# Dispatch of a slot mixture: logits made once, by slot, with a running token maximum

**Profiler page.** How to read it: one execution, slowest core, us unless ns; L and a number is a source line. 1 busy time by engine, 2 the same in 40 slices (tenths; PEclk the granted TensorE clock), 3 DMA queues, 4 the chain that set the end, 5 groups by cost and what they waited for, 6 DMA issues and landing times. The chain is left out here.

```text
span 1773.6 us, 25683 instructions
## 1 busy us (share of the span) xinstructions
PE 1460.1 (82%) x7868; PEld 1117.4 (63%) x7869; DVE 817.6 (46%) x1600; ACT 583.1 (33%) x1244; POOL 532.0 (30%) x720
## 2 busy tenths in 40 slices
PE   6999999240999999995379996587778699999988
PEld 4666665240888888884246553455555487777877
DVE  3555655540323322323366652545544266666621
ACT  1333333010223223322034554233333455555410
POOL 3111210436066464101444260212211233434400
PEclk8999999555999999997679998788988899999999
DMA  2000100714033232004446541111130122322335
GB/s 77 17 17 17 33 6 13 254 50 157 22 102 123 91 119 86 24 27 118 75 84 98 88 65 39 36 30 30 55 105 24 61 78 77 105 87 80 106 100 155
DMA packets 102061, 129.88 MB, mean 73 GB/s; under 512 B 9330, under 2 KB 80434, under 8 KB 99954
## 3 DMA queue, kind: packets, MB, share of 16 engines
q1 hardware_dynamic: 94162, 95.49, 20.2%
q0 software_dynamic: 7552, 33.56, 5.8%
q10 hardware_dynamic: 288, 0.07, 0.0%
HBM read 87.15 MB, written 29.10 MB: 66 GB/s over the span
## 5 line engine op out<-in xcount | busy, mean ns | idle before, releaser
L2487 POOL TENSOR_TENSOR l1fe_w_lo<-l1f_stage,l1fe_w_hi 128x768 fp32r<-128x768 f32 x64 | 119.1, 1863 | 213.8 <-ACT l1fe_w_hi L2507 213.8
L1929 DVE TENSOR_TENSOR l0f_prod<-l0f_silu,l0f_u 128x512 f32<-128x512 f32 x78 | 53.7, 688 | 257.9 <-ACT l0f_silu L1648 254.6
L1648 ACT ACTIVATE l0f_silu<-l0f_g 128x512 f32<-128x512 f32 x78 | 46.7, 599 | 229.5 <-PE l0f_u L1673 229.5
L2622 DVE TENSOR_TENSOR l1fe_h_lo<-l1fe_prod,l1fe_h_hi 128x512 fp32r<-128x512 f32 x64 | 89.2, 1394 | 50.4 <-ACT l1fe_h_hi L2525 50.4
L434 ACT ACTIVATE l_prob<-l_score,l_nmax 128x256 f32<-128x256 f32 x128 | 59.4, 469 | 127.8 <-DVE l_nmax L629 71.2
L60 POOL TENSOR_TENSOR l_nwt<-l_rstd 128x2 f32<-128x2 f32 x48 | 9.4, 196 | 304.9 <-DVE l_rstd L92 302.4
L1581 POOL TENSOR_TENSOR l0f_w_lo<-l0f_stage,l0f_w_hi 128x2048 fp32r<-128x2048 f32 x21 | 96.5, 4594 | 1.7
L1287 DVE TENSOR_REDUCE l_nm<-l_s 128x4 f32<-128x1024 f32 x64 | 78.0, 1219 | 39.4 <-PE l_s L1170 39.4
L1671 PE MATMUL l0f_yp<-l0f_w_hi,l0f_ht_hi 128*128 x312 | 94.3, 302 | 0.2 <-ACT l0f_y L1642 0.2
L2542 PE MATMUL l1fe_y<-l1fe_w_hi,l1fe_h_hi 128*128 128x256 f32 x256 | 76.7, 300 | 17.1 <-DVE l1fe_h_lo L2622 16.1
L1673 PE MATMUL l0f_yp<-l0f_w_lo,l0f_ht_hi 128*128 x312 | 88.0, 282 | 0.0
(11 more groups left out here) (313 smaller groups left out, 3989.3 us busy)
## 6 DMA issues: line engine op xcount, KB each, us to landing
l0f_stage<-in_L_ffn_w_gate_up POOLq DMA_DIRECT2D x16, 1024.0 KB, 5.1
l0f_stage<-in_L_ffn_w_down POOLq DMA_DIRECT2D x8, 1024.0 KB, 6.2
l1f_comb<-l1fd_combt SPq DMA_DIRECT2D x16, 512.0 KB, 3.2
l1f_stage<-in_L_ffn_Wg SPq DMA_DIRECT2D x16, 512.0 KB, 4.9
l1f_stage<-in_L_ffn_Wu SPq DMA_DIRECT2D x16, 512.0 KB, 5.8
l1f_stage<-in_L_ffn_Wd SPq DMA_DIRECT2D x16, 512.0 KB, 6.6
l0f_sorted_x<-l0f_zeros SPq DMA_DIRECT2D x1, 4992.0 KB, 18.2
l0f_rows<-l0f_sorted_x SPq DMA_DIRECT2D x39, 128.0 KB, 2.1
```

Source lines behind the costliest of these rows:

```text
L2487: pool.tensor_tensor(w_lo[s][:, part], stage[s][:, part], w_hi[s][:, part].bitcast(F32), ALU.subtract).then_inc(w_lo_done, 1)
L2622: dve.tensor_tensor(h_lo[i][:], prod[i][:], h_hi[i][:].bitcast(F32), ALU.subtract)\
```

**Old kernel.**

| | us |
|---|---|
| median of 3 runs | 1779.72 |
| lowest, highest | 1776.55, 1782.31 |
| the profiled execution's own time | 1775.43 |
| its span | 1773.6 |
| PE busy in the span | 1460.1 (82%) |
| DVE busy in the span | 817.6 (46%) |
| ACT busy in the span | 583.1 (33%) |
| POOL busy in the span | 532.0 (30%) |

**Reference program.**

```python
x = _layernorm(x, norm_g, norm_b)
se = _layernorm(slot_embeds, slot_g, slot_b) * scale
logits = jnp.einsum('bnd,esd->bnes', x, se)
dispatch = jax.nn.softmax(logits, axis=1)                                        # over the tokens
combine = jax.nn.softmax(logits.reshape(x.shape[0], x.shape[1], -1), axis=-1)    # over the slots
slots = jnp.einsum('bnd,bnes->besd', x, dispatch)
...
return jnp.einsum('bns,bso->bno', combine, eout)
```

**Change tried.** The token-major logits, their maxima, their turns and their copies are gone. The slot-major logits of a batch now stay in PSUM, in four banks of 128 x 2 x 256. After the slot maximum of a bank, VectorE takes it into a running maximum over all slot tiles, `top`, and only then ScalarE takes the dispatch's exponential. At the end of the batch TensorE turns `top`, VectorE reduces it to one number a token and puts its negative on a diagonal, and TensorE adds ones x diagonal into the four banks. ScalarE takes the exponential of the shifted banks straight into the combine tile, which is stored once per batch. GpSimd adds up that tile and TensorE ends the row sums. Slots are multiplied in halves, the first half within the batch. Two batches are normalised ahead of the first, three buffers hold normalised tokens, and the loop over batches is unrolled.

```diff
-    SLOTS_CREDIT = 8
-    COMB_CREDIT = 4
-    DISP_CREDIT = 2
+    XH = 3
...
-        comb_ps = pb("combp", [P, 2, HALF])
-        disp_ps = [pb(f"dispp{i}", [P, 2, SEQ]) for i in range(2)]
+        st_ps = [pb(f"st{q}", [P, 2, SEQ]) for q in range(QUARTERS)]
...
+            def add_up(b):
+                src = comb_t[b % 2]
+                pool.wait_ge(comb_exp, QUARTERS * (b + 1))
+                pool.tensor_tensor(part4[:], src[:, 0:4, :], src[:, 4:8, :], ALU.add).then_inc(sum_step, 1)
+                pool.wait_ge(sum_step, 3 * b + 1)
+                pool.tensor_tensor(part2[:], part4[:, 0:2, :], part4[:, 2:4, :], ALU.add).then_inc(sum_step, 1)
+                pool.wait_ge(sum_step, 3 * b + 2)
+                if b >= 1:
+                    pool.wait_ge(turn_full, filled("sum", b - 1))
+                pool.tensor_tensor(part1[:], part2[:, 0, :], part2[:, 1, :], ALU.add).then_inc(sum_step, 1)
+            normalise(0)
+            normalise(1)
+            for b in range(BATCH):
+                if b + 2 < BATCH:
+                    normalise(b + 2)
+                add_up(b)
...
+            def dispatch_exp(b, q):
+                n = QUARTERS * b + q
+                i = q % 2
+                act.wait_ge(max_done, n + 1)
+                act.wait_ge(top_step, 8 * b + 2 * q + 2)
...
+            def combine_exp(b, q):
+                act.wait_ge(shifted, QUARTERS * b + q + 1)
...
+                act.activation(comb_t[b % 2][:, 2 * q:2 * q + 2, :], st_ps[q][:], ACT.Exp).then_inc(comb_exp, 1)
+            for b in range(BATCH):
+                act.wait_ge(turn_full, filled("x", b))
+                act.activation(xt_hi[b % 2][:], bank("x", b)[:].rearrange("p (k t) n -> p k (t n)", k=KD), ACT.Copy)\
+                   .then_inc(xt_hi_done, 1)
+                dispatch_exp(b, 0)
+                if b >= 1:
+                    slots_take(b - 1, 1, 0)
+                dispatch_exp(b, 1)
+                if b >= 1:
+                    slots_take(b - 1, 1, 1)
+                dispatch_take(b, 0)
+                dispatch_exp(b, 2)
+                dispatch_take(b, 1)
+                dispatch_exp(b, 3)
+                slots_take(b, 0, 0)
+                dispatch_take(b, 2)
+                slots_take(b, 0, 1)
+                dispatch_take(b, 3)
+                for q in range(QUARTERS):
+                    combine_exp(b, q)
...
+            def logits(b, q):
...
+                if b >= 1:
+                    pe.wait_ge(comb_exp, QUARTERS * (b - 1) + q + 1)
...
+            def shift(b, q):
+                if q == 0:
+                    pe.wait_ge(diag_step, 2 * (b + 1))
+                for j in range(2):
+                    ins = pe.matmul(st_ps[q][:, j, :], ones[:], diag[:].rearrange("p t n -> p (t n)"), start=False,
+                                    stop=True, skip_group_check=True)
+                ins.then_inc(shifted, 1)
+            for b in range(BATCH):
+                turn_x(b)
+                logits(b, 0)
+                if b >= 1:
+                    slots(b - 1, 1, 0)
+                logits(b, 1)
+                if b >= 1:
+                    slots(b - 1, 1, 1)
+                    add_rows(b - 1)
+                turn_dispatch(b, 0)
+                logits(b, 2)
+                turn_dispatch(b, 1)
+                logits(b, 3)
+                slots(b, 0, 0)
+                turn_dispatch(b, 2)
+                turn_top(b)
+                slots(b, 0, 1)
+                turn_dispatch(b, 3)
+                for q in range(QUARTERS):
+                    shift(b, q)
...
+            def slot_max(b, q):
...
+                dve.tensor_reduce(neg_max[q % 2][:], st_ps[q][:], AX.X, ALU.max, negate=True).then_inc(max_done, 1)
+            def token_max(b, q):
+                if q == 0 and b >= 1:
+                    dve.wait_ge(turn_full, filled("top", b - 1))
+                for j in range(2):
+                    at = 8 * b + 2 * q + j
+                    if at % 8:
+                        dve.wait_ge(top_step, at)
+                        dve.tensor_tensor(top[:], top[:], st_ps[q][:, j, :], ALU.max).then_inc(top_step, 1)
+                    else:
+                        dve.tensor_copy(top[:], st_ps[q][:, j, :]).then_inc(top_step, 1)
+            def place_top(b):
+                dve.wait_ge(turn_full, filled("top", b))
+                dve.tensor_reduce(neg_top[:], bank("top", b)[:, 0:NT, :], AX.X, ALU.max, negate=True)\
+                   .then_inc(free("top", b), 1)
...
+                for t in range(NT):
+                    dve.tensor_scalar(diag[:, t, :], ident[:], neg_top[:, t:t + 1], None, ALU.mult)\
+                       .then_inc(diag_step, 1)
-            for twice in range(2):
-                statistics(-1, 1, twice)
-                normalise(-1, 1, twice)
+            for b in range(2):
+                for twice in range(2):
+                    statistics(b, twice)
+                    normalise(b, twice)
...
+            for b in range(BATCH):
+                ahead = b + 2 < BATCH
...
+                slot_max(b, 0)
+                token_max(b, 0)
+                if ahead:
+                    statistics(b + 2, 0)
+                divide(b, 0)
+                slot_max(b, 1)
+                token_max(b, 1)
+                if ahead:
+                    normalise(b + 2, 0)
+                    statistics(b + 2, 1)
+                divide(b, 1)
+                slot_max(b, 2)
+                token_max(b, 2)
+                if b >= 1:
+                    row_sums(b - 1)
+                divide(b, 2)
+                slot_max(b, 3)
+                token_max(b, 3)
+                if ahead:
+                    normalise(b + 2, 1)
+                divide(b, 3)
+                place_top(b)
+            row_sums(BATCH - 1)
```

More of the change, by code:

```diff
@@ L1984, in dispatch_tokens @@
         ident = sb("ident", [P, P])
+        ones = sb("ones", [P, P], F32R)
+        one = sb("one", [P, 1])
         g_sb = sb("g", [P, D])
@@ L2024, in dispatch_tokens @@
         se_ready = sem("se_ready")
-        xt_turned = sem("xt_turned")
+        turn_full = sem("turn_full")
+        turn_free = [sem(f"turn_free{i}") for i in range(2)]
         xt_hi_done = sem("xt_hi_done")
-        xt_ready = sem("xt_ready")
-        comb_logits = sem("comb_logits")
-        comb_max = sem("comb_max")
+        logits_done = sem("logits_done")
+        max_done = sem("max_done")
+        top_step = sem("top_step")
+        disp_exp = sem("disp_exp")
+        inv_ready = sem("inv_ready")
+        disp_ready = sem("disp_ready")
+        diag_step = sem("diag_step")
+        shifted = sem("shifted")
         comb_exp = sem("comb_exp")
-        inv_step = sem("inv_step")
-        comb_turned = sem("comb_turned")
-        comb_taken = sem("comb_taken")
+        sum_step = sem("sum_step")
         comb_stored = [sem(f"comb_stored{i}") for i in range(2)]
[L2035 to L2041, removed]
         slots_done = sem("slots_done")
@@ L2045, in dispatch_tokens, with bank, filled, free @@
         x_dram = x_in.rearrange("b (t p) d -> b p t d", p=P)
-        se_banks = [turn_ps[0][:].rearrange("p a b -> p (a b)"), turn_ps[1][:].rearrange("p a b -> p (a b)"),
-                    slot_ps[0][:], slot_ps[1][:]]
+        turn_order = []
+        for b in range(BATCH):
+            turn_order += [("x", b)]
+            turn_order += [("sum", b - 1)] * (b > 0)
+            turn_order += [(0, b), (1, b), (2, b), ("top", b), (3, b)]
+        turn_order += [("sum", BATCH - 1)]
+        turn_no = {job: n for n, job in enumerate(turn_order)}
+        def bank(kind, b):
+            return turn_ps[turn_no[kind, b] % 2]
+        def filled(kind, b):
+            return turn_no[kind, b] + 1
+        def free(kind, b):
+            return turn_free[turn_no[kind, b] % 2]
+        def emptied(kind, b):
+            return free(kind, b), turn_no[kind, b] // 2 + 1
         block = ctx.enter_context(nc.Block())
@@ L2053, in pairs_of, with load @@
             return ap.rearrange("p (t r s) -> p t r s", t=4, r=2)
[L2055 to L2059, removed]
         @block.sync
         def _(sp):
[L2063 to L2078, removed]
+            def load(b):
+                if b >= 2:
+                    sp.wait_ge(norm_step, 2 * (b - 1))
+                sp.dma_start(x_sb[b % 2][:], x_dram[b]).then_inc(x_loaded[b % 2], 16)
+            load(0)
             sp.dma_start(ident[:], ident_in).then_inc(weights_in, 16)
@@ L2081, in _ @@
             sp.dma_start(b_sb[:], norm_b.partition_broadcast(P)).then_inc(weights_in, 16)
[L2082 to L2086, removed]
-            load_first_weights(sp)
[L2088 to L2091, removed]
+            load(1)
+            load(2)
+            load_first_weights(sp)
+            for b in range(BATCH):
+                if b + 3 < BATCH:
+                    load(b + 3)
+                sp.wait_ge(comb_exp, QUARTERS * (b + 1))
```

(162 more changed lines are left out.)

191 lines of the change are left out of this document (48 added, 143 removed).

**After the run.** Change in run time: -2.9%.

The kernel after takes 1727.1 us (1724.72 to 1729.64), the kernel before, on the same chip, 1778.1 us: 51.0 us less, ratio 0.9714, 95% interval 0.9684 to 0.9744.

The account below looks back on a forecast made before the run. The prediction held that no engine fills a dispatch batch, the engines waiting in turn. 59 us from eight shorter batches, less 12 us ahead of the stage, plus 15 us at the end made 62 us: 1718 us, between 1694 and 1745.

Parts of the forecast that it names:

- the reading of the waits: Dispatch stage: no engine fills the 34.0 us batch; VectorE waits 59.6 us for token-major logits, ScalarE 88.2 us for maxima.
- The token-major turns: Dispatch stage, old order: eight turns per batch go, together with the second set of logits and their copies.
- The length of the new batch: Dispatch stage: steps along VectorE's order, waits included, sum to 26.6 us; eight batches win 8 x 7.4 = 59 us.
- The token maximum: In each batch on VectorE: eight steps of 128x256 at 0.43 us each, 3.5 us in all, on the path.
- The exponentials: In each batch along VectorE's order: exponentials waited for, 3.6 us.
- The end: Last batches: no further look-ahead, two slot products instead of four behind, against row sums and a larger store; 15 us won.
- The cost ahead of the first batch: Ahead of the stage: two batches normalised instead of one; two more rounds of 5.9 us each cost 12 us.
- The case for the other side: Dispatch stage: TensorE at lower clock, GpSimd's sums delaying; batch 34 us again, prologue's 12 us remain, 1792 us; slower: chance 0.03.

**Why the prediction was right, and where it was not.**

**The time was right, and what was said to bound the stage was not.** Forecast were 62 us less (1718 us, 1694 to 1745): 59 us from shorter batches and 15 us at the end, less 12 us ahead of the first batch. It became 51 us less (1727.1 us, ratio 0.9714, 0.9684 to 0.9744). The main cause is TensorE's work in the first 15 to 18 us of a batch, a batch being the time from one split of the tokens on VectorE to the next (34.0 us before, 26.4 us after). There the kernel before made 24 token-major products of 512 columns, the first 24 products of the slot-major logits and all four slot products of the batch before, and TensorE was busy for 14.5 of 15.4 us between the split and the second slot maximum. The change takes the 24 products and two of the four slot products out. With both put back into the kernel after, and everything else of the change left in, it took 1776.5 us, 0.9999 of the kernel before (0.9984 to 1.0014). The products alone cost 29.2 us, the slot products alone 7.1 us, both 49.4 us: the slot products fill room that the missing products made. With both put back a batch took 32.1 us, so they are 5.7 of the 7.6 us won in a batch. The remaining 1.8 us a batch (12.8 us over seven) and 3.0 us at the end are offset by 13.1 us more ahead of the first split; that the two totals agree so closely rests on this balance, which is chance.

**The step that failed first was the reading of the waits.** The prediction said that no engine fills a batch, that the engines wait for one another in turn, and that the change pays by the 59.6 us for which VectorE waited for token-major logits and the 88.2 us for which ScalarE waited for their maxima. Such sums are over the whole batch. Cut into stretches, TensorE is full in the first half, and the waits there are waits for it: with TensorE's products of both kinds put back, and no token-major maximum, exponential, turn or copy, the first two slot maxima stood 6.8 and 14.5 us behind the split again, against 7.8 and 15.4 us before and 3.5 and 7.2 us after. (The token-major turns were also counted as eight a batch; the trace has sixteen of 128x128 with four copies. The sum does not use the count.)

**The length of the new batch was right: 26.6 us forecast, 26.4 us measured.** It was summed along VectorE's order, waits included. VectorE does not fill the new batch either: it is busy for 16.20 of 26.60 us and TensorE for 20.35, so that the words about engines waiting in turn fit the kernel after better than the kernel before. That the sum came so near is in part luck, because errors within it cancelled. The token maximum was given 0.43 us and took 0.415. The exponentials were to be waited for 3.6 us; VectorE waited 18.3 us for them over eight batches, 2.3 us each. Not foreseen was that the turn of quarter 1 waits for the inverse of the row sums, because both use one bank: moving that inverse ahead of the second divide took 12.2 us off the kernel (1714.9 us, 1.5 us a batch). GpSimd's hold on the last divide (1.6 us, below) had no term in the sum either.

**The end was mis-sized.** Beside the eighth batch's 7.4 us the prediction booked 15 us for the missing look-ahead of the last two batches and for two slot products fewer, together 22.4 us; from the last split to the experts' products it became 12.0 us (49.1 to 37.1). The last batch of the kernel before looked no further ahead either, and the second last of the kernel after is only 0.7 us shorter than the mean. Up to the end of ScalarE's last copy of slots 15.4 us were won (40.1 us from the last split before, 24.7 us after); 3.4 us of them went again, because the block now ends with the last store and the row sums. In the kernel after that copy starts at 1344.19 us and the inverse of the row sums at 1348.03 us:

```profile
1344.19 0.66 ACT L2147 ACTIVATE l1f_arena<-l1fd_slot 128x256 f32<-128x256 f32 x2 [1.06 <-PE l1fd_slot L2282]
...
1346.14 0.72 POOL L2130 TENSOR_TENSOR l1fd_part<-l1fd_part 128x256 f32<-128x256 f32 x1
...
1347.01 0.98 PE L2272 MATMUL l1fd_turn<-l1fd_one,l1fd_part 128*128 128x1 f32 x4 [2.85 <-POOL l1fd_part L2130]
1348.03 0.17 DVE L2382 RECIPROCAL l1f_inv_rows<-l1fd_turn 128x2 f32<-128x2 f32 x1 [8.65 <-PE l1fd_turn L2272]
...
1349.40 3.04 ACT L2530 ACTIVATE l1fe_w_hi<-l1f_stage 128x768 fp32r<-128x768 f32 x4 [4.55 <-PEq L1970]
```

The 10.4 us between the 22.4 us booked and the 12.0 us won are nearly the whole gap between forecast and result. What the block waits for last is the row sums and not the last store. The queue of that store, issued at 1342.32 us, waited 4.0 us for it to land, until about 1346.7 us, and then 1.4 us more at the end of the block (waits of its queue, 1342.2 to 1348.6 us):

```profile
SPq L2098 <- DMA l1f_comb<-l1fd_combt: 4.0, 1, 4.0
SPq L1970 <- PEq L1970: 1.4, 1, 1.4
```

**The cost ahead of the first batch was right: 12 us forecast for normalising two batches there instead of one, 13.1 us measured** (18.6 to 31.7 us from the first statistics to the first split). With one batch normalised ahead instead of two the kernel took 1716.9 us, 10.2 us less: that part of the change is a cost, and a batch grew by only 0.7 us without it.

**The case for the other side did not come.** It was that TensorE, with half of its work gone, falls to its lower clock, that GpSimd's sums hold the others up, and that a batch takes 34 us again. Not half of the work went: TensorE is busy for 20.35 us of a batch against 25.84 us. The granted clock was 0.66 to the first slot maximum and 0.67 ahead of the fourth, so some logits did run slower, but over the batch it was 0.87 against 0.90 before. GpSimd did hold the last divide, with the normalisation's gain and bias; both are in the 26.4 us.

**What stays open.** Without the combine's part (the second set of logits, or the token maximum and the shift that replace it) the kernel after had a batch of 20.3 us and the kernel before one of 25.5 us. Of these 5.1 us some 1.9 us are VectorE's longer wait for logits and some 1 us its longer wait for GpSimd's Newton steps, and TensorE's granted clock was 0.94 against 0.78. How they divide between the slots' place, the clock and VectorE's new order was not measured, nor what makes up the 1.8 us a batch by which the kernel with both kinds of products put back is still quicker than the kernel before.

**What to carry to other kernels.**

Before sums of waits are read as the price of a handshake, cut one turn of the loop at its milestones and look at the busy time of every engine in each stretch: an engine with 76% of a batch (25.84 of 34.0 us) can be full for half of it. Work that costs little alone (two slot products, 0.5 us a batch) can cost much beside other work (2.1 us more with the products), so put parts back together as well as one by one. A new job in a ring of shared banks needs its consumer placed as early as its producer: one reciprocal of 0.16 us, made behind the third token maximum instead of ahead of the second divide, cost 12.2 us. And a kernel that takes the same time as another need not spend it in the same places: compare the stretches before equal totals are read as equal causes.

**What the runs showed of the hardware that was not expected.**

GpSimd stretches VectorE's divide. In a batch of the kernel after, the last divide's two instructions take 2.25 us, while others of the same form take 0.62 us a pair; two GpSimd operations, the gain and the bias, run beside them:

```profile
1236.02 1.27 POOL L2115 TENSOR_TENSOR l1fd_xh<-l1fd_xh,l1fd_g 128x512 f32<-128x512 f32 x1 [4.89 <-DVE l1fd_xh L2335]
...
1236.54 2.25 DVE L2365 TENSOR_SCALAR l1fd_dispt<-l1fd_dispt,l1fd_invd 128x256 f32<-128x256 f32 x2
...
1237.37 1.26 POOL L2118 TENSOR_TENSOR l1fd_xh<-l1fd_xh,l1fd_b 128x512 f32<-128x512 f32 x1
```

The divide ends near 1238.8 us, with the second GpSimd operation (1238.63 us). The kernel before shows the same on its third divide, 1.62 us beside one GpSimd operation. The Trainium skill, "SBUF — State Buffer", section "SBUF: two separate sides", says that GpSimd's operations and VectorE's in a two-port mode take one shared pair of ports as an exclusive lock, for a whole instruction each. The trace agrees, with 1.6 us lost here; that the divide runs in such a mode, no run shows.

Products put ahead of others can take over their slow start. In a batch of the kernel after TensorE stood idle for 2.23 us until the split. Then the granted clock was 0.56 while the first quarter's logits ran (twelve products in 2.5 us), which is near the lower of the two levels, 1.2 GHz, and 1.00 from 1222.4 us on:

```profile
1216.20:1218.60 2.40, 2.40 (x12) 2.40 (x13) 0.00 (x0) 0.00 (x0) 2.32 (x2) 0.56 1.01 310
```

With the token-major products put back ahead of them, and 2.22 us of waiting for the split as well, these products took the slow stretch: twelve in 4.4 us (1222.97 to 1227.41 us), at a granted clock of 0.52 up to 1226.5 us and 1.00 behind it. The same twelve logits products then took 1.4 us, and the first slot maximum came 3.3 us later, and not 4.4 us.
